# Four spectral layers: a sequence's tail spread over two more steps, and its last products stored interleaved

### What is the reference?

```python
def _hamilton(a, b): ...          # 16 products of components, signed sums into 4
def _to_quaternion(x):            # x, its difference along the sequence, its roll, its cosine
    ...
def _attention(x, aw, ab, pw, pb):
    q, k, v = jnp.split((x @ aw + ab).reshape(B, S, H, 3 * HD), 3, axis=-1)
    qk = _hamilton(_to_quaternion(q), _to_quaternion(k))
    qkv_p = _hamilton(qk, _to_quaternion(v))
    f = jnp.fft.fftn(qkv_p.astype(jnp.complex64), axes=(-3, -2))
    out = jnp.fft.ifftn(f * _spectral_filter(S), axes=(-3, -2)).real
    return (out[..., 0] * (1.0 + 0.1 * _modulation(S))).reshape(B, S, E) @ pw + pb
def _layer(x, p):
    x = x + _attention(_layernorm(x, ln1w, ln1b), aw, ab, pw, pb)
    h = _layernorm(x, ln2w, ln2b)
    return x + jax.nn.gelu(h @ fw + fb, approximate=False) @ mw + mb
for i in range(4):
    x = _layer(x, ...)
```

### What does the change do?

The filter of sequence g moves behind all four product instructions of g+1 on VectorE. The projection back, the attention addition and the second statistics of a sequence come one step later than before, its second normalisation, MLP and last addition one step later as well, and a second drain step follows the last one. The order within a step changes on TensorE (back first, then the next transpose, then the turn), ScalarE (both normalisations first, gelu near the end) and GpSimd. The tile `last` keeps the interleaved order of `comp`, so VectorE writes it in unbroken rows and TensorE reads every second column of it.

```diff
@@ steps_of_all_layers
-    at(H1.STEPS)
+    for g in range(2):
+        at(H1.STEPS + g)
@@
-        last = sb("last", [P, 4, ST, D])
+        last = sb("last", [P, 4, SEQ])
@@ GpSimd body
+                if p.on(2).real():
+                    differences(p.on(2))
                 if p.on(3).real():
                     power(p.on(3), mv_a, ...)
-                if p.on(2).real():
-                    differences(p.on(2))
-                if p.real():
-                    power(p, mv_c, ...)
+                if p.on(-1).real():
+                    power(p.on(-1), mv_c, ...)
@@ TensorE turn, back, out
-                        end = pe.matmul(ps_w[:, 0, t * P:(t + 1) * P], last[:, i, t, :], sign[:], start=(i == 1),
+                        of = last[:, i, :].rearrange("p (d t) -> p t d", t=ST)
+                        end = pe.matmul(ps_w[:, 0, t * P:(t + 1) * P], of[:, t, :], sign[:], start=(i == 1),
             def back(p):
+                pe.wait_ge(y_add.sem, y_add.at(p.g - 1, 1))
                 pe.wait_ge(m_add.sem, m_add.at(p.g - 2, 1))
-            def out(p, added):
-                pe.wait_ge(y_add.sem, y_add.at(added, 1))
+            def out(p):
+                pe.wait_ge(y_add.sem, y_add.at(min(p.g + 1, H1.STEPS - 1) ..., 1))
@@ TensorE body (behind = p.on(-2).real(), was p.on(-1).real())
+                if p.on(-1).real():
+                    back(p.on(-1))
+                if ahead:
+                    turn_normal_a(p.on(2))
                 if here:
                     turn(p)
-                if behind:
-                    turn_normal_c(p.on(-1))
-                if here:
-                    to_frequencies(p)
-                if ahead:
-                    turn_normal_a(p.on(2))
-                if behind:
-                    hidden(p.on(-1))
-                if here:
-                    back(p)
                 if ahead:
                     project(p.on(2), 0)
                     project(p.on(2), 1)
+                if here:
+                    to_frequencies(p)
+                if behind:
+                    turn_normal_c(p.on(-2))
+                if ahead:
                     project_differences(p.on(2), 0)
                 if behind:
-                    out(p.on(-1), p.g if here else p.g - 1)
+                    hidden(p.on(-2))
                 if ahead:
                     project_differences(p.on(2), 1)
+                if behind:
+                    out(p.on(-2))
@@ ScalarE body (behind = p.on(-2).real(), was p.on(-1).real())
+                if ahead:
+                    scale(p.on(2), rstd_a, ...)
+                if behind:
+                    scale(p.on(-2), rstd_c, ...)
+                if ahead:
+                    normal_a(p.on(2))
                 if here:
                     turned(p)
-                if behind:
-                    normal_c(p.on(-1))
-                if ahead:
-                    normal_a(p.on(2))
-                if behind:
-                    gelu(p.on(-1))
                 if ahead:
                     evict(p.on(2))
+                if behind:
+                    normal_c(p.on(-2))
+                if ahead:
                     differences(p.on(2), 0)
                     turns_of(p.on(2))
                     differences(p.on(2), 1)
-                if p.on(3).real():
-                    scale(p.on(3), rstd_a, ...)
-                if here:
-                    scale(p, rstd_c, ...)
+                if behind:
+                    gelu(p.on(-2))
                 if ahead:
                     cosines(p.on(2))
@@ VectorE multiply_last
-                    dve.tensor_tensor(last[:, 2 * n:2 * n + 2, :, :].rearrange("p i t d -> p i d t"),
-                                      comp[:, 2 * n:2 * n + 2, :].rearrange("p i (d t) -> p i d t", t=ST), v,
-                                      ALU.mult).then_inc(hamilton.sem, 1)
+                    dve.tensor_tensor(last[:, 2 * n:2 * n + 2, :], comp[:, 2 * n:2 * n + 2, :], v, ALU.mult).then_inc(hamilton.sem, 1)
@@ VectorE body
                     product(p.on(1), 1)
-                if here:
-                    filter_rows(p)
+                if behind:                       # p.on(-1).real()
+                    add_attention(p.on(-1))
                     product(p.on(1), 2)
-                if here:
-                    add_attention(p)
+                if behind:
+                    statistics_c(p.on(-1))
                     product(p.on(1), 3)
-                if here:
-                    statistics_c(p)
+                if p.real():
+                    filter_rows(p)
                     outer(p.on(1))
                     ...
-                if p.on(-1).real():
-                    add_gelu(p.on(-1))
+                if p.on(-2).real():
+                    add_gelu(p.on(-2))
                     multiply_last(p.on(1))
```

More of the change, by code:

```diff
@@ L2444, in body @@
             def body(p):
+                if p.on(2).real():
+                    differences(p.on(2))
                 if p.on(3).real():
                     power(p.on(3), mv_a, mv_a_done, veps_a, less_a, rstd_a, shift_a, pow_a, xn_a_done)
-                if p.on(2).real():
-                    differences(p.on(2))
-                if p.real():
-                    power(p, mv_c, mv_c_done, veps_c, less_c, rstd_c, shift_c, pow_c, xn_c_done)
+                if p.on(-1).real():
+                    power(p.on(-1), mv_c, mv_c_done, veps_c, less_c, rstd_c, shift_c, pow_c, xn_c_done)
             steps_of_all_layers(pool, body)
@@ L2468, in turn_normal_c @@
             def turn_normal_c(p):
-                pe.wait_ge(a_ev.sem, a_ev.at(min(p.g + 2, H1.STEPS - 1) if isinstance(p.g, int) else p.g + 2, 1))
+                pe.wait_ge(a_ev.sem, a_ev.at(min(p.g + 4, H1.STEPS - 1) if isinstance(p.g, int) else p.g + 4, 1))
                 for t in range(ST):
@@ L2476, in turn_normal_a @@
                 pe.wait_ge(a_ev.sem, a_ev.at(p.g - 1, 1))
-                pe.wait_ge(c_ev.sem, c_ev.at(max(p.g - 3, -2) if isinstance(p.g, int) else p.g - 3, 1))
+                pe.wait_ge(c_ev.sem, c_ev.at(max(p.g - 5, -2) if isinstance(p.g, int) else p.g - 5, 1))
                 for t in range(ST):
@@ L2509, in hidden @@
                     end.then_inc(h_mm.sem, 1)
-            def out(p, added):
-                pe.wait_ge(y_add.sem, y_add.at(added, 1))
+            def out(p):
+                pe.wait_ge(y_add.sem, y_add.at(min(p.g + 1, H1.STEPS - 1) if isinstance(p.g, int) else p.g + 1, 1))
                 pe.wait_ge(m_add.sem, m_add.at(p.g - 1, 1))
@@ L2535, in body @@
             def body(p):
-                here, ahead, behind = p.real(), p.on(2).real(), p.on(-1).real()
+                here, ahead, behind = p.real(), p.on(2).real(), p.on(-2).real()
+                if p.on(-1).real():
+                    back(p.on(-1))
+                if ahead:
+                    turn_normal_a(p.on(2))
                 if here:
                     turn(p)
-                if behind:
-                    turn_normal_c(p.on(-1))
-                if here:
-                    to_frequencies(p)
-                if ahead:
-                    turn_normal_a(p.on(2))
-                if behind:
-                    hidden(p.on(-1))
-                if here:
-                    back(p)
                 if ahead:
@@ L2619, in body @@
             def body(p):
-                here, ahead, behind = p.real(), p.on(2).real(), p.on(-1).real()
+                here, ahead, behind = p.real(), p.on(2).real(), p.on(-2).real()
+                if ahead:
+                    scale(p.on(2), rstd_a, shift_a, pow_a, a_tr, xn_a, xn_a_done)
+                if behind:
+                    scale(p.on(-2), rstd_c, shift_c, pow_c, c_tr, xn_c, xn_c_done)
+                if ahead:
+                    normal_a(p.on(2))
                 if here:
                     turned(p)
-                if behind:
-                    normal_c(p.on(-1))
-                if ahead:
-                    normal_a(p.on(2))
-                if behind:
-                    gelu(p.on(-1))
                 if ahead:
                     evict(p.on(2))
+                if behind:
+                    normal_c(p.on(-2))
+                if ahead:
                     differences(p.on(2), 0)
@@ L2633, in body @@
                     differences(p.on(2), 1)
-                if p.on(3).real():
-                    scale(p.on(3), rstd_a, shift_a, pow_a, a_tr, xn_a, xn_a_done)
-                if here:
-                    scale(p, rstd_c, shift_c, pow_c, c_tr, xn_c, xn_c_done)
+                if behind:
+                    gelu(p.on(-2))
                 if ahead:
@@ L2689, in multiply_last @@
                 dve.wait_ge(w_mm.sem, w_mm.at(p.g - 1, 1))
-                for n, v in enumerate((strided(rows[:, p.u, 2, :], [ST * HD, 2], [ST, D], [1, ST]),
-                                       strided(odd[:, p.u, 3, :], [5 * SEQ, 2], [ST, D], [1, ST]))):
```

(8 more changed lines are left out.)

### What does the profiler show before the change?

The page is one execution under the profiler, slowest core; times in us unless marked ns, Lnnn a source line. Parts: engine busy times, 40 slices in busy tenths (PEclk is TensorE's granted clock), DMA queues, the critical chain, the costliest instruction groups (busy, mean ns, idle before and its releaser), DMA issues. The chain is left out here.

```text
span 3855.1 us, 66978 instructions
## 1 busy us (share of the span) xinstructions
PE 2748.5 (71%) x15772; PEld 2053.8 (53%) x15773; DVE 2302.9 (60%) x7419; ACT 1732.5 (45%) x4685; POOL 1374.4 (36%) x1758
## 2 busy tenths in 40 slices
PE   4777777750995541598688888896777777777768
PEld 2555555540885431587455565553555555555554
DVE  4776777661443543244555556455777777777764
ACT  3665665520332210233454555523666666666642
POOL 2222222216001434200477776613444444444421
PEclk9777777755998775799688888986988988988988
DMA  5000000001111010111000000000000000000000
GB/s 158 1 1 1 1 1 1 1 1 46 40 39 36 25 17 26 41 41 51 9 7 9 6 9 6 16 24 0 0 0 1 0 0 1 0 1 1 0 1 22
DMA packets 74229, 61.55 MB, mean 16 GB/s; under 512 B 11620, under 2 KB 66628, under 8 KB 73511
## 3 DMA queue, kind: packets, MB, share of 16 engines
q1 hardware_dynamic: 65448, 42.00, 3.7%
q0 software_dynamic: 8576, 17.58, 1.7%
HBM read 34.70 MB, written 24.84 MB: 15 GB/s over the span
## 5 line engine op out<-in xcount | busy, mean ns | idle before, releaser
L1896 POOL TENSOR_SCALAR grp_e<-grp_e,grp_inverse 128x256 f32<-128x256 f32 (+1 forms) x512 | 381.8, 764 | 154.7 <-DVE grp_inverse L2114 154.0
L2015 ACT ACTIVATE grp_e<-grp_s_all,grp_low 128x256 f32<-128x256 f32 (+1 forms) x512 | 229.3, 449 | 248.6 <-DVE grp_low L2094 245.6
L2464 PE MATMUL spec_ps_w<-ident,spec_last 128*128 128x128 f32 x256 | 90.3, 456 | 247.4 <-DVE spec_last L2693 247.4
L2094 DVE CUSTOM_DVE_ANT_0 grp_s_all<-grp_ps_s,grp_table 128x256 f32<-128x256 f32 (+1 forms) x512 | 172.9, 355 | 100.1 <-PE grp_ps_s L1947 77.4
L682 PE MATMUL moe_ps_n<-ident,moe_row 128*128 128x128 f32 x148 | 45.0, 304 | 245.9 <-DMA moe_row<-slots_in 245.0
L749 DVE TENSOR_TENSOR moe_hiddenT<-moe_silu,moe_ps_b 128x512 f32<-128x512 f32 x146 | 100.3, 687 | 199.7 <-PE moe_ps_b L690 191.5
L2464 PEld LDWEIGHTS spec_ps_w<-ident,spec_last 128*128 128x128 f32 x256 | 65.8, 316 | 286.9 <-DVE spec_last L2693 286.9
L1947 PE MATMUL grp_ps_s<-grp_xT,grp_qT 64*128 64x256 f32 (+1 forms) x1024 | 172.9, 420 | 27.3 <-DVE grp_low L2094 26.5
L1109 PE MATMUL mix_ps_t<-ident,mix_p_all 128*128 128x128 f32 x384 | 110.6, 346 | 112.9 <-DVE mix_p_all L1377 112.6
L1087 PE MATMUL mix_ps_s<-mix_kx,mix_qT 128*128 128x144 f32 (+1 forms) x532 | 181.2, 433 | 9.4 <-ACT mix_qT L1196 8.6
L1202 ACT ACTIVATE mix_p_all<-mix_s_all,mix_low_all 128x128 f32<-128x128 f32 (+1 forms) x265 | 119.4, 451 | 150.1 <-DVE mix_low_all L1318 149.7
(11 more groups left out here) (367 smaller groups left out, 8341.5 us busy)
## 6 DMA issues: line engine op xcount, KB each, us to landing
moe_row<-slots_in SPq DMA_DIRECT2D x150, 64.0 KB, 1.7
slots_out<-moe_out SPq DMA_DIRECT2D x144, 64.0 KB, 1.6
slots_in<-zeros SPq DMA_DIRECT2D x1, 4800.0 KB, 18.5
moe_w<-in_moe_w SPq DMA_DIRECT2D x2, 2048.0 KB, 10.3
slots_in<-moe_rows_in,moe_slot_now POOLq DMA_INDIRECT x128, 2.2
out<-x SPq DMA_DIRECT2D x1, 2048.0 KB, 8.7
one_found<-slots_out,one_slot_now POOLq DMA_INDIRECT x76
grp_found<-slots_out,grp_slot_now POOLq DMA_INDIRECT x64
```

The source lines that it names most:

```text
L1896: pool.tensor_scalar(e[:, t, h, 0:keys(t)], e[:, t, h, 0:keys(t)], inverse[:, t, h:h + 1], None, ALU.mult).then_inc(shared.sem, 1)
L2015: act.activation(e[:, t, h, 0:keys(t)], s_all[:, h % 4, 0:keys(t)], ACT.Exp, bias=low[:, t, h:h + 1], scale=-1.0, accum_out=total[:, t, h: ...
L2094: dve.tensor_tensor_reduce(s_all[:, h % 4, 0:keys(t)], ps_s[score_bank(t, h // 2, fronted)][h % 2][:, 0:keys(t)], table[:, h, P * t:P * t ...
L2464: end = pe.matmul(ps_w[:, 0, t * P:(t + 1) * P], last[:, i, t, :], sign[:], start=(i == 1), stop=(i == 3))
```

### How fast was the old version?

| what | value |
|---|---|
| median of 3 runs | 3863.41 us |
| the profiled execution | 3856.89 us, its span 3855.1 us |
| mean granted clock of the span | 0.826 |
| the spectral layers in the span | roughly 2690 to 3770 us |
| one step (first product of the turn at 3204.29, the next at 3221.30) | 17.01 us |
| TensorE busy over the span | 2748.5 us (71%) |
| VectorE busy over the span | 2302.9 us (60%) |
| ScalarE busy over the span | 1732.5 us (45%) |
| GpSimd busy over the span | 1374.4 us (36%) |

### What was expected?

A ring of waits bounds the 17.01 us step; it moves to ScalarE at 14.1 us. Saving 2.9 us in 64 steps, 186, less some 8 for the additional drain step, gives 3686 us, between 3630 and 3755.

### Did it help?

New time over old: 0.9727, so faster.

The changed kernel takes 3756.49 us, the median of 4 runs (3748.64 to 3764.10), against 3863.22 us for the kernel before in the same comparison: a ratio of 0.9727, with a 95% interval from 0.9705 to 0.9750. The kernel became 107 us faster, and the forecast of 3686 us (3630 to 3755) lies 70 us too low.

What follows compares the result with a forecast made beforehand.

Steps and rivals of the forecast that it cites:

- VectorE's ring: Waits bounding the 17.01 us step; VectorE's for the filter (1.84) and attention addition (1.77) should go, 3.6 us a step.
- The last products: VectorE's products before the turn: from 1048 ns to about 685 with unbroken rows, 0.55 us a step with overlap.
- The new ring: Moves to ScalarE: 10.4 us of work, waits for turn 1.5, projection 1.1, difference products 0.8, signals 0.3: 14.1 us.
- the forecast path: On ScalarE, gelu, both table loads and the cosines come ahead of the normalisation that TensorE transposes before the next turn.
- The step that failed: TensorE, no longer long idle, does the turn in 2.0 instead of 3.3 us; its floor is near 12.
- a way to a slower kernel: TensorE's gelu wait, over 2 us, keeps the clock low all step: 17.3 us a step, 3890 us; slower 0.04.

### Why the gain came, and why the prediction was too low

**The main cause of the gain is the new order, which takes two waits off VectorE's ring.** Before, VectorE waited 1.84 us a step for the spectrum and 1.77 us for the attention's projection, TensorE then waited 3.67 us for VectorE's last products, and a step took 17.03 us. After, the filter waits 0.1 us over 39 steps and the attention addition not at all; VectorE waits 2.47 us a step for the MLP's second matrix instead. That is 1.14 us less waiting, and with 0.58 us less work in the last products it comes to 1.72 of the 1.75 us by which the mean step fell. With the new order alone, the last products stored as before, the kernel took 3771.74 us against 3858.01: 86 us, about four fifths of the 107. No run separates the moved filter from the attention addition that comes a step later, nor either from the new orders on ScalarE and GpSimd.

**The last products were priced rightly, but not their effect.** They fell from 1048 to 681 ns, where 685 was forecast, and 0.55 us a step, 35 us in all, was put down for them. With the storage alone changed the kernel took 3792.76 us, a gain of 65 us: in some steps the turn behind TensorE's shorter wait also ran at full clock (a mean of 345 ns a record instead of 395). On top of the new order the storage is worth some 15 us (3771.74 to 3756.49), no more than the spread of one kernel's runs (3748.64 to 3764.10 us).

**The new ring has the forecast length, but in one part not the forecast path.** The prediction said 14.1 us a step: 10.4 us of ScalarE's work, 3.4 us of waits for the turn, the projection and the difference products, 0.3 for signals. A step at full clock takes 13.9 us, with 10.60 us of ScalarE's work in it; ScalarE waits 1.33 us for the turn, 1.08 for the projection and 0.58 for the difference products, where 1.5, 1.1 and 0.8 were estimated. But the prediction had the next turn held by what ScalarE does after gelu: a table load, the cosines and the normalisation. In the trace TensorE's second matrix of the MLP (2.05 us), VectorE's addition (0.42) and its last products, or the attention's projection beside them, take longer: the last products end at 3211.68 us, and the turn starts at 3211.93. With the last products as long as before and only the order new, TensorE waited for them in 22 of 38 steps, and a step at full clock took 14.3 us. When the attention's projection was given another bank, so that TensorE no longer waited 0.5 to 0.8 us for it, a short step lost less than 0.1 us, as the last products, which then ended 0.05 us ahead of the turn, held it. That a sum of ScalarE's work and waits came out within 0.2 us is thus in part luck.

**The step that failed is TensorE's clock.** The prediction said that TensorE would no longer be idle for long, and so would do the turn in 2.0 us instead of 3.3. That was put into every step, and it holds for about half of them. TensorE traded one wait of 3.67 us for a wait of 1.9 us for gelu and one of 0.5 to 0.8 us for the shared bank, and in 27 of 63 steps the granted clock falls behind the wait for gelu: a mean of 0.80 in such a step, 1.00 in a short one, these being a mix of its two levels, 1.2 and 2.4 GHz, and the upper level throughout. In a long step the MLP's second matrix takes 2.71 us instead of 2.05, the projection 1.22 instead of 0.71, six records of the turn (two to a product; the prediction called them products) 1.49 instead of 0.87. All these lie on the ring, and the step takes 16.8 us instead of 13.9: 27 times 2.9 is 78 us. Filling the wait for gelu with four idle products, and changing nothing else, brought the clock to 1.00 in all these steps and the time from 3756.49 to 3680.77 us, 76 us less and 5 us from the forecast of 3686. Two misses of opposite sign, short steps of 13.9 us for 14.1 and the four longer ones below, help it to come so close. The prediction knew this risk as a way to a slower kernel, with all steps long, and gave it a chance of 0.04; that it could strike every second step, inside a faster kernel, was not in its range.

The Trainium skill, in "TensorE: Matmul & The Clock Gate", section "What's actually happening", says that the throttled clock is the default and that activity releases it. The filled kernel agrees: its granted clock is 1.00 in the stretch from 3200 to 3300 us, where the changed kernel's is 0.86.

**A smaller term was missing.** In five steps of the first layer ScalarE loads a third table, in 1.28 us, ahead of the normalisation. The four of these steps that lie in the full pipeline take 16.57 us instead of 14.17, some 10 us in all. The load itself makes TensorE wait only 0.48 us for the normalisation; behind that wait the turn runs at the lower clock (six records in 1.49 us), the granted clock of the step is 0.90, and ScalarE waits 2.90 us for the turn instead of 1.37. The clock that failed the forecast is in these steps too, and the filling left it at 0.90 there. The Trainium skill, in "ScalarE: Activation LUTs", section "What ACT_TABLE_LOAD costs", states about 1283 ns for a load and about 1380 ns more for a drain at each switch. The trace agrees with the first (1283 ns on average) and not with the second: the load starts 0.02 us after gelu has ended (at 3208.40), and the cosines start 0.01 us after the load has (3208.42 + 1.28, then 3209.71).

The drain step at the end was put at 8 us; what follows the last turn became 5.1 us longer. In sum, 78 us for the clock and 10 for the four steps with a load, less some 13 for short steps of 13.9 us instead of 14.1, are 75 us, near the 70 by which the forecast was low.

What stays open is why of two gelu waits of 1.89 and 1.90 us one is followed by a lower clock and the other is not, and why the third table load appears in the first layer only. No run tried either. The filled wait shows that the clock makes the steps long; what decides in which step it falls is not shown.

### What carries over to other kernels?

When a change turns one long wait of TensorE into several short ones, read the granted clock step by step, and give the steps two lengths in the forecast unless a row shows full clock after such waits. Where the ring runs through TensorE's products, a few idle products in its wait are a cheap test of how much of the step is clock: here they turned 15.3 us a step into 14.1. After a loop is reordered, count the table loads by line again.

### What was not expected of the hardware?

- More work made the kernel faster: four products of 256 columns in each step, 1.99 us of TensorE inside its wait for gelu, took 76 us off the time.
- The clock does not follow the length of one wait. With the storage alone changed, the turn ran six of its records in 0.87 us behind a wait of 3.01 us (at 3205.98 us), while the MLP's second matrix of the changed kernel slowed to 2.71 us behind a wait of 1.90 us. Taking away a second, shorter wait halved the number of long steps.
- VectorE needs 1048 ns for a 128x512 product that writes interleaved columns apart and 681 in unbroken rows. TensorE hardly notices: at full clock its weight load from every second column took 197 ns (median in the filled kernel), from unbroken columns 192 (with the new order alone).
